# VectorE's program written out for all nineteen steps, the other engines in a loop over two

## The diff under test

VectorE's call of `steps`, which writes out steps 0 to 3 and 14 to 18 and loops over the rest, becomes a loop of the building program over all 19 steps. VectorE's program then has no loop and no register values. The instructions that compute, and their order, stay; the programs of the other engines stay.

```diff
@@ -860,7 +860,8 @@
                     divide1(a, 0)
                     divide1(a, 1)
 
-            steps(dve, run)
+            for t in range(NB + LAG["C"]):
+                run(t, t % 2)
```

## The program it belongs to

```python
def reference(x, ctx_1024, ...):
    # causal window of 128 plus 16 prefix keys, 16 heads of 16
    x = _layernorm(x + _L0_attn_ref(x, w_qkv, w_out))
    # causal attention on ctx_1024, one head of 256
    x = _layernorm(x + _L0_xattn_ref(x, ctx_1024, ctx_1024, wq_w, wq_b, wk_w, wk_b, wv_w, wv_b, 1))
    # four experts with nested widths 256, 128, 64, 32; attention of 8 heads of 32 over all 256 tokens
    x = _layernorm(x + _L0_ffn_ref(x, router_prob, norm_w, norm_b, q_w, ..., o_b))
    return x
```

## Where the time went without the edit

| | before |
|---|---|
| time, median of 3 | 684.1 us (681.92 to 685.38) |
| profiled execution's time | 685.32 us |
| its span | 683.6 us |
| granted TensorE clock, mean | 0.984 |
| TensorE busy | 647.6 us (95%) |
| VectorE busy | 500.3 us (73%), 1820 instructions |
| ScalarE busy | 348.1 us (51%) |
| GpSimd busy | 275.4 us (40%) |
| chain that ended last | PE 76%, DVE 11%, issue 5%, ACT 3% |
| DMA queues of kind "instruction" | 26 packets, 0.43 MB; 35 packets, 0.29 MB |

### Profiler output for the unedited kernel

One profiled execution on the slowest core, in us unless ns is written; L12 is line 12 of the kernel. 1 busy time (PEld: TensorE's weight loads), 2 busy tenths in 40 slices (PEclk: granted clock), 3 DMA queues, 4 the chain that ended last, 5 costly groups with the idle time before them and its releaser, 6 DMA issues.

```text
span 683.6 us, 17921 instructions
## 1 busy us (share of the span) xinstructions
PE 647.6 (95%) x6141; PEld 462.9 (68%) x6141; DVE 500.3 (73%) x1820; ACT 348.1 (51%) x788; POOL 275.4 (40%) x492
## 2 busy tenths in 40 slices
PE   7899899999999999999999999999999999979785
PEld 5446577777767777677776777677777677757553
DVE  4647587888778787878868787777878787866462
ACT  2134636565554647455563656456464746526431
POOL 3132635444334535434343534334453543424311
PEclk9789999999999999999999999999999999999998
DMA  8851616153341616134151605225161524300000
GB/s 261 229 165 38 195 40 186 40 168 81 93 142 46 184 54 185 39 111 135 50 174 46 192 31 169 78 66 169 49 177 55 154 72 134 100 16 3 16 16 16
DMA packets 46893, 71.38 MB, mean 104 GB/s; under 512 B 3760, under 2 KB 39280, under 8 KB 43760
## 3 DMA queue, kind: packets, MB, share of 16 engines
q1 hardware_dynamic: 46832, 70.67, 35.0%
HBM read 41.30 MB, written 29.36 MB: 103 GB/s over the span
## 4 chain that ended last, share of the span: by engine, by line
PE 76%; DVE 11%; issue 5%; ACT 3%; DMA 2%; POOL 2%; SPq 0%; DVEq 0%; ACTq 0%; POOLq 0%
PE acc L875 8%; PE misc L881 7%; PE misc L875 7%; PE col_ps L1107 4%; PE acc L1135 4%; PE acc L1082 4%; PE row_ps L942 4%; PE misc L1159 3%; PE row_ps L875 2%; PE col_ps L1055 2%; PE row_ps L964 2%; PE misc L889 2%; PE row_ps L1115 2%; PE misc L1013 2%; PE acc L1140 2%
## 5 line engine op out<-in xcount | busy, mean ns | idle before, releaser
L437 POOL TENSOR_TENSOR rstd<-vare,minus_half 128x2 f32<-128x2 f32 (+1 forms) x48 | 38.7, 807 | 187.8 <-DVE nmean L647 147.8
L430 POOL TENSOR_TENSOR parts<-rest,parts 128x512 bf16<-128x512 f32 x32 | 38.0, 1192 | 154.2 <-ACT parts L494 154.2
L720 DVE CUSTOM_DVE_ANT_0 unused<-row_ps,CST 128x256 f32<-128x256 f32 x256 | 92.8, 420 | 8.1 <-issue 7.8
L588 ACT ACTIVATE PT<-col_ps 128x512 f32<-128x512 f32 x128 | 69.8, 601 | 24.6 <-PE col_ps L1109 24.6
L422 POOL TENSOR_SCALAR_AFFINE_SELECT PT<-PT 128x512 f32<-128x512 f32 x128 | 82.0, 641 | 0.0
L875 PE MATMUL acc<-XT,W 128*128 128x256 f32 x256 | 73.2, 395 | 0.1
L753 DVE RECIPROCAL rsum<-acc 128x128 f32<-128x128 f32 (+1 forms) x64 | 36.8, 615 | 31.3 <-PE acc L1082 31.2
L710 DVE TENSOR_REDUCE nmax<-row_ps 128x4 f32<-128x512 f32 x64 | 43.4, 680 | 20.7 <-PE row_ps L937 20.2
L942 PE MATMUL row_ps<-K,Q 96*128 96x256 bf16 x256 | 51.0, 282 | 1.5 <-DVE nmax L720 0.9
L875 PEld LDWEIGHTS acc<-XT,W 128*128 128x128 f32 x256 | 43.4, 191 | 13.3 <-issue 8.6
L588 ACT ACTIVATE PT<-row_ps 128x512 f32<-128x512 f32 x64 | 38.1, 595 | 23.7 <-PE row_ps L1115 23.7
(11 more groups left out here) (167 smaller groups left out, 1721.3 us busy)
## 6 DMA issues: line engine op xcount, KB each, us to landing
stacks_dram<-parts SPq DMA_DIRECT2D x32, 384.0 KB, 4.0
Q<-stacks_dram SPq DMA_DIRECT2D x16, 768.0 KB, 5.7
K<-stacks_dram SPq DMA_DIRECT2D x16, 768.0 KB, 5.6
stacks_dram<-parts SPq DMA_DIRECT2D x32, 256.0 KB, 3.8
XT<-in_xT SPq DMA_DIRECT2D x16, 256.0 KB, 5.6
stacks_dram<-parts SPq DMA_DIRECT2D x32, 128.0 KB, 4.1
XR<-in_x SPq DMA_DIRECT2D x16, 256.0 KB, 2.8
CT<-in_ctxT SPq DMA_DIRECT2D x16, 256.0 KB, 5.5
```

The costliest lines, as they stand in the source:

```text
L430: nc.gpsimd.tensor_tensor(parts[:, i, 2, :, :].rearrange("p m t -> p (m t)"), rest[:, i, :], parts[:, i, 1, :, :].rearrange("p m t -> p (m ...
L437: nc.gpsimd.tensor_tensor(rstd[:, i:i + norms, :], vare[:, i:i + norms, :], minus_half[:, 0:2 * norms].rearrange("p (n q) -> p n q", q=2), ...
L588: nc.scalar.activation(PT1[:, j // 3, j % 3, :], BANKS[COL_BANKS1[j % 3]], ACT.Exp, scale=0.25).then_inc(exp1, 1)
L720: last = nc.vector.tensor_tensor_reduce(unused[:, h, :], row_ps[:, (j + 1) % 2, u * S:u * S + S], mask_last[:], -1.0, 3.0e38, ALU.add, ALU ...
```

## On the chip

The kernel now needs 1.0% less time.

The changed kernel takes 676.74 us (median of 6 runs, 675.39 to 679.74), the kernel before in the same comparison 684.74 us (6 runs). The ratio is 0.9898, 95% interval 0.9877 to 0.9919: 5.5 to 8.4 us less.

The account below looks back on a forecast made before the run. TensorE, busy 95% of the span, was taken as the bound, held up by VectorE at back edges. 684.1 us less 5.5 for the jumps plus 0.5 for written-out code gave 679.1 us, range 674.5 to 684.0 us.

Parts of the forecast that it names:

- 5.5 us in all: VectorE's four loop back edges, steps 4 to 13: about 1.4 us each reaches the end, so about 5.5 us goes.
- written-out code: Ten more written-out VectorE steps: at most 4 us added if its instruction supply lengthens them; 0.5 us taken.
- The strongest way to the other side: Issue stalls like the drain's 3.07 us in each of ten written-out steps: 14 us cost, giving 692.6 us.
- The other engines' jumps: Other engines keep their back edges in the loop; none expected to take VectorE's place, no cost added.

## Afterwards

### Why the prediction was right, and where its reasons were not

The prediction said 679.1 us, in a range of 674.5 to 684.0; the kernel took 676.74 us against 684.74 us in the same comparison, ratio 0.9898.

**The cause: VectorE fetched its loop body again at each of the four jumps back.** In the trace of the kernel before VectorE stood still for 2.84 us after the jump with nothing awaited. The prediction priced that at 1.4 us of the end for each jump and 5.5 us in all. This was right: with the loop kept but its body pushed 82 instructions on, by memsets that VectorE does while it idles at the start, the gap was gone and steps 4 to 13 took 383.78 us instead of 389.71. That is 5.9 us, 1.5 us a jump. With a body of four steps and one jump, one gap of 2.77 us stayed and cost 1.4 us. Jumps back over two instructions, added to the written-out program, cost nothing (382.99 us against 382.92). The DMA queue that carries VectorE's instructions, q14, moved 35 packets before and 16 with the shifted loop, 4.8 fewer for each jump. Between 200 and 500 us the loop before fetched 19 of them, one inside the 2.84 us gap, and the shifted loop none.

The Trainium skill, Runtime: NRT & Kernel Launch, section "Instruction fetch mechanics", says that a taken branch out of the held window of two blocks stalls for a DMA fetch. The runs agree: jumps over two instructions are free, and the long one that stalls has a fetch in its gap. It also says that the instructions come in blocks of 16 KiB (256 instructions). For VectorE the traces differ, and they decide: a packet of q14 carries 8.3 KB (0.29 MB in 35), and one of TensorE's q8 16.5 KB (0.43 MB in 26). Why the position matters stays open. A pass of 324 instructions that begins behind 284 others was fetched again each time, behind 366 and 448 it was not, and neither was one of 321 behind 368. No run was made to find the boundary.

**Why it lands on the path.** The prediction said that TensorE fills its two score banks and then has to wait for VectorE's first maxima, and fills about half of the gap with other products. Right: 2.8 us of gap cost 1.4 to 1.5 us of the end, and in steps 4 to 13 TensorE waited 4.4 us in all for VectorE's maxima before the change and by the same view not once after it. Where VectorE's own wait was put down to TensorE in the timeline (2.57 to 2.80 us at the four places), its lack of instructions was the cause; TensorE had delivered 2 us before.

**A term left out: registers.** The prediction took it that no arithmetic and no wait changes. Nearly: in the loop the awaited values are computed in registers, and that costs. In the kernel with a body of four steps the loop's steps take 38.36 to 38.38 us and the written-out steps behind them 38.29. With the loop kept and no gap, the ten steps take 383.6 to 383.8 us; written out, 382.92. So 0.7 to 0.9 us of the 6.8 us comes from constants in place of registers. The prediction had no such term.

**The term that was mis-sized: written-out code.** The prediction added 0.5 us, and up to 4 us at worst (0.3 to 0.5 us a step would be 3 to 5), because steps 14 and 15, written out for all engines, took 38.7 to 38.9 us against 38.38. For VectorE that term is zero: with it written out, these ten steps are the shortest of all, 38.29 us. The longer steps are TensorE's doing, the likelier cause it named. With TensorE written out too, the steps take 38.9 to 39.1 us throughout, the ten steps 389.73 us, and the kernel 685.66 us, ratio 1.0005. So the 5.5 us for the jumps was a little small (5.9), the 0.5 us should have been nought, and some 0.8 us for the registers was missing. Together steps 4 to 13 gave 6.8 us and not 5.0, which is 1.8 of the 3.0 us by which the kernel gained more than was forecast. The rest of the 8 us I take for scatter, which is argued and not shown: in the traces the start is 2.25 us shorter at a granted clock of 0.91 against 0.83 in the first 40 us, and the drain 0.9 us longer.

**The strongest way to the other side** was a stall of 3.07 us on issue in the drain, taken as a sign that written-out code runs dry. No such stall came in the new steps. The old one is there in every kernel of the study, 3.1 to 3.7 us, with the loop or without, and the traces speak against code: in none of them does a q14 packet fall into it. VectorE reads the tile `misc` there, and starts 0.11 us after TensorE has written it. The last product into it in the kernel before, in the timeline, ends at 614.12 us, and VectorE starts at 614.23:

```profile
613.28 0.84 PE L1041 MATMUL misc<-V,PT 128*128 128x256 f32 x2
```

After the change that product ends at 605.55 us and VectorE starts at 605.66. The ends of products are modelled, so the wait for TensorE is inferred from these rows; that no code was fetched in it is shown. It was no sign of what written-out code costs.

**The other engines' jumps.** The prediction expected none of them to take VectorE's place. Right: after the change all steps from 4 to 13 take 38.29 us, though TensorE, ScalarE, GpSimd and SyncE still jump after every second one. TensorE's loop is not fetched again: between 200 and 500 us its queue q8 has no packet, before the change or after.

### What to carry to other kernels

Look at the first instruction after a loop's back edge in the timeline, and in the chain of waits at that place. If an engine stands still there with nothing awaited, ask the dma view whether a packet of its instruction queue falls into the gap. Here it did, and the gap was a fetch; the 3.07 us of "issue" in the drain had none. Whether a fetch costs depends on what another engine needs from the one that stands still. Writing out that one program removes it, but so does a shift of the body's place in the program, or a rotation of the loop, and an edit ahead of the loop may bring it back; a comparison of two looped kernels can differ by this alone (here 5.9 us of 685). Write out engine by engine, and look at the step lengths after each: here VectorE's program gained about 1% by it and TensorE's gave it all back.

### What the runs showed of the hardware

- A jump back over a body of 324 or 632 VectorE instructions (by the traces) stopped it for 2.84 and 2.77 us, with one packet of q14 inside each gap; over two instructions there was no cost in the steps (0.07 us in ten of them, four with a jump).
- 82 small memsets at the start of a program, which compute nothing that is used, made a kernel 5.9 us faster (685.09 to 679.16 us, ratio 0.9914), by moving a loop body. The same body of 324 instructions stopped VectorE for 2.84 us at a jump in one position and for nothing that can be seen in two others.
- Fetching shows in the page's DMA queues: q14 had 35 packets before, 22 written out, 15 or 16 with a loop that wasn't fetched again. Such a loop ran from 200 to 500 us without one packet. TensorE's queue, q8, went from 26 to 52 when TensorE was written out.
- Working out the awaited values in registers cost VectorE's program 0.07 to 0.09 us a step of 38.3 us.
